# A graph-attention layer on one core: scores laid out by heads, range middles and masks moved to ScalarE, a pair of tiles in single VectorE instructions, and two other orders

### Which function is being tuned?

```python
mask = adj.astype(jnp.float32) + jnp.eye(n, dtype=jnp.float32)
q = (h @ Wq.T + bq).reshape(n, N_HEADS, D_K)
k = (h @ Wk.T + bk).reshape(n, N_HEADS, D_K)
v = (h @ Wv.T + bv).reshape(n, N_HEADS, D_K)
scores = jnp.einsum('nhd,mhd->hnm', q, k) / jnp.sqrt(jnp.float32(D_K))
scores = jnp.where(mask[None, :, :] == 0, jnp.float32(-1000000000.0), scores)
attn = jax.nn.softmax(scores, axis=-1)
ctx = jnp.einsum('hnm,mhd->nhd', attn, v).reshape(n, D_MODEL)
attn_out = ctx @ Wo.T + bo
h1 = _layer_norm(h + attn_out, ln1_g, ln1_b)
ff = jax.nn.relu(h1 @ W1.T + b1) @ W2.T + b2
h2 = _layer_norm(h1 + ff, ln2_g, ln2_b)
```

### What does the change do?

The scores of a step, before stored slot by slot with the 8 heads innermost, are stored head by head with the slots innermost, in the steps and in tile 0; the columns that the small matmuls (`ell_pe`) carry are ordered in the same way. For a pair of tiles, the tiles' own rows (product, reduction, weighting) are one instruction for both where there were two; the normalized weights of those rows go to a new tile, `own_p`. The mask's last step (`-MISSING * m + MISSING`) and the middles and starts of the ranges (`starts_dve`) are made by ACT; only tile 0's middles stay on DVE. At step 11 `norm_probs_dve` stands ahead of tile 0's maximum and subtraction, and on ACT the feed-forward evictions `dense(2)` stand ahead of tile 0's exponential. In the last two steps ACT's `dense(2)` stands behind the edge exponentials, and one gain and bias on GpSimd stand after the loop.

```diff
--- before.py
+++ after.py
...
+        def own_weights(q):
+
+            return own_p[:, 0:q.T * q.own * HEADS].rearrange("p (t s h) -> p t s h", t=q.T, h=HEADS)
+
         def score_tiles(q):
-            return scores[:, 0:q.T * q.S * HEADS].rearrange("p (t s h) -> p t s h", t=q.T, h=HEADS)
+
+            return scores[:, 0:q.T * q.S * HEADS].rearrange("p (t h s) -> p t h s", t=q.T, h=HEADS)
 
         def unit_scores(q, lo, hi):
 
-            all_units = score_tiles(q)[:, :, 1:, :]
+            all_units = score_tiles(q)[:, :, :, 1:]
             if q.nu == 1:
-                return all_units[:, :, lo:hi, :]
-            return all_units[:, 0, :, :].rearrange("p (u r) h -> p u r h", r=q.room)[:, :, lo:hi, :]
+                return all_units[:, :, :, lo:hi]
+            return all_units[:, 0, :, :].rearrange("p h (u r) -> p u h r", r=q.room)[:, :, :, lo:hi]
 
         def mask_units(q):
...
             nc.vector.scalar_tensor_tensor(m, hit, 0.0, m, ALU.is_gt, ALU.mult).then_inc(mask_link, 1)
-            dve.wait_ge(mask_link, 4 * q.p + 3)
-            nc.vector.tensor_scalar(m, m, -MISSING, MISSING, ALU.mult, ALU.add).then_inc(mask_link, 1)
-
-        def starts_dve(dve, q):
-
-            first = ps[:, SMALL, 0:q.U]
+
+        def starts0_dve(dve):
+
+            q = TILE0
             dve.wait_ge(starts_ps, q.p + 1)
-            nc.vector.scalar_tensor_tensor(units(neg_mids, q), first, 2.0, units(spill, q), ALU.mult, ALU.subtract)
-            nc.vector.tensor_copy(lists(q)[:, :, q.room], first).then_inc(starts_ready, 1)
+            nc.vector.scalar_tensor_tensor(units(mids, q), ps[:, SMALL, 0:q.U], -2.0, units(spill, q), ALU.mult, ALU.add
+                                           ).then_inc(starts_ready, 1)
 
         def rt_dve(dve, q):
-            dve.wait_ge(distance, q.p + 1)
+            dve.wait_ge(distance, 2 * q.p + 1)
...
             dve.wait_ge(edge_scores, q.b + 1)
-            dst = spread(q).rearrange("p u (k h) -> p u k h", h=HEADS)
-            nc.vector.tensor_tensor(dst, hot(q).unsqueeze(3).to_broadcast([P, q.U, q.k, HEADS]),
-                                    s_edge[:, 0:q.U, :].unsqueeze(2).to_broadcast([P, q.U, q.k, HEADS]), ALU.mult
+            dst = spread(q).rearrange("p u (h k) -> p u h k", h=HEADS)
+            nc.vector.tensor_tensor(dst, hot(q).unsqueeze(2).to_broadcast([P, q.U, HEADS, q.k]),
+                                    s_edge[:, 0:q.U, :].unsqueeze(3).to_broadcast([P, q.U, HEADS, q.k]), ALU.mult
                                     ).then_inc(spread_ready, 1)
 
...
-            for ti in range(q.T):
-                keys = own_slots(q, ti)[:, :, 0:D]
-                last = nc.vector.tensor_tensor(keys, keys, q_own[q.par][:, ti:ti + 1, :].to_broadcast([P, q.own, D]), ALU.mult)
-            last.then_inc(own_product, 1)
+            keys = slots[q.par][:, 0:q.T * q.own, 0:D].rearrange("p (t s) d -> p t s d", t=q.T)
+            nc.vector.tensor_tensor(keys, keys, q_own[q.par][:, 0:q.T, :].unsqueeze(2).to_broadcast([P, q.T, q.own, D]), ALU.mult
+                                    ).then_inc(own_product, 1)
             dve.wait_ge(own_product, q.b + 1)
             wait(dve, own_weighted, q.b)
-            for ti in range(q.T):
-                keys = own_slots(q, ti)[:, :, 0:D].rearrange("p s (h d) -> p s h d", d=DK)
-                to = score_tiles(q)[:, ti]
-                if q.nu == 1:
-                    last = nc.vector.tensor_reduce(to[:, 0:q.own, :], keys, AX_X, ALU.add)
-                else:
-                    last = nc.vector.tensor_reduce(to[:, 0, :], keys[:, 0], AX_X, ALU.add)
-                    if q.A:
-                        last = nc.vector.tensor_reduce(unit_scores(q, 0, 1)[:, :, 0, :], keys[:, 1:], AX_X, ALU.add)
+            if q.nu == 1:
+                last = nc.vector.tensor_reduce(score_tiles(q)[:, :, :, 0:q.own].rearrange("p t h s -> p t s h"),
+                                               keys.rearrange("p t s (h d) -> p t s h d", d=DK), AX_X, ALU.add)
+            else:
+                keys = keys[:, 0].rearrange("p s (h d) -> p s h d", d=DK)
+                last = nc.vector.tensor_reduce(score_tiles(q)[:, 0, :, 0], keys[:, 0], AX_X, ALU.add)
+                if q.A:
+                    last = nc.vector.tensor_reduce(unit_scores(q, 0, 1)[:, :, :, 0], keys[:, 1:], AX_X, ALU.add)
...
-            dve.wait_ge(mask_link, 4 * q.p + 4)
+            dve.wait_ge(mask_ready, q.p + 1)
...
             if q.A:
                 own = unit_scores(q, 0, q.A)
-                m = mask_units(q)[:, :, 0:q.A].unsqueeze(3).to_broadcast([P, q.U, q.A, HEADS])
+                m = mask_units(q)[:, :, 0:q.A].unsqueeze(2).to_broadcast([P, q.U, HEADS, q.A])
                 nc.vector.tensor_tensor(own, own, m, ALU.add)
             for i, us in enumerate(q.rounds):
                 dve.wait_ge(ell_ps, done + i + 1)
                 n = len(us)
                 u = slice(us[0], us[0] + n)
-                src = ps[:, ELL + i % 2, 0:n * q.k * HEADS].rearrange("p (u k h) -> p u k h", k=q.k, h=HEADS)
-                m = mask_units(q)[:, u, q.A:].unsqueeze(3).to_broadcast([P, n, q.k, HEADS])
+                src = ps[:, ELL + i % 2, 0:n * q.k * HEADS].rearrange("p (u h k) -> p u h k", k=q.k, h=HEADS)
+                m = mask_units(q)[:, u, q.A:].unsqueeze(2).to_broadcast([P, n, HEADS, q.k])
                 nc.vector.tensor_tensor(unit_scores(q, q.A, q.room)[:, u], src, m, ALU.add).then_inc(ell_taken, 1)
             dve.wait_ge(ell_taken, done + len(q.rounds))
             wait(dve, tr_ps, q.b)
             s = score_tiles(q)
             tops = top_rec[:, 0:q.T, 0:HEADS]
-            nc.vector.tensor_reduce(tops, s.rearrange("p t s h -> p t h s"), AX_X, ALU.max).then_inc(top_ready, 1)
+            nc.vector.tensor_reduce(tops, s, AX_X, ALU.max).then_inc(top_ready, 1)
             dve.wait_ge(top_ready, q.b + 1)
-            nc.vector.tensor_tensor(s, s, tops.unsqueeze(2).to_broadcast([P, q.T, q.S, HEADS]), ALU.subtract).then_inc(below_ready, 1)
+            nc.vector.tensor_tensor(s, s, tops.unsqueeze(3).to_broadcast([P, q.T, HEADS, q.S]), ALU.subtract).then_inc(below_ready, 1)
...
             sums = total_p[:, 0:q.T, :]
             rec = top_rec[:, 0:q.T, HEADS:]
-            nc.vector.tensor_reduce(sums, s.rearrange("p t s h -> p t h s"), AX_X, ALU.add).then_inc(total_ready, 1)
+            nc.vector.tensor_reduce(sums, s, AX_X, ALU.add).then_inc(total_ready, 1)
             dve.wait_ge(total_ready, q.b + 1)
             nc.vector.reciprocal(rec, sums).then_inc(recip_ready, 1)
             dve.wait_ge(recip_ready, q.b + 1)
             if q.nu == 1:
-                own = s[:, :, 0:q.own, :]
-                last = nc.vector.tensor_tensor(own, own, rec.unsqueeze(2).to_broadcast([P, q.T, q.own, HEADS]), ALU.mult)
+                last = nc.vector.tensor_tensor(own_weights(q).rearrange("p t s h -> p t h s"), s[:, :, :, 0:q.own],
+                                               rec.unsqueeze(3).to_broadcast([P, q.T, HEADS, q.own]), ALU.mult)
             else:
-                own = s[:, 0, 0:1, :]
-                last = nc.vector.tensor_tensor(own, own, rec[:, 0:1, :], ALU.mult)
+                own = s[:, 0, :, 0]
+                last = nc.vector.tensor_tensor(own, own, rec[:, 0, :], ALU.mult)
                 if q.A:
-                    own = unit_scores(q, 0, 1)[:, :, 0, :]
+                    own = unit_scores(q, 0, 1)[:, :, :, 0]
                     last = nc.vector.tensor_tensor(own, own, rec.to_broadcast([P, q.U, HEADS]), ALU.mult)
...
         def own_sum_dve(dve, q):
 
             dve.wait_ge(own_probs, q.b + 1)
-            for ti in range(q.T):
-                v = own_slots(q, ti)[:, :, D:].rearrange("p s (h d) -> p s h d", d=DK)
-                if q.nu == 1:
-                    p = score_tiles(q)[:, ti, 0:q.own, :]
-                    last = nc.vector.tensor_tensor(v, v, p.unsqueeze(3).to_broadcast([P, q.own, HEADS, DK]), ALU.mult)
-                else:
-                    p = score_tiles(q)[:, ti, 0:1, :]
-                    last = nc.vector.tensor_tensor(v[:, 0:1], v[:, 0:1], p.unsqueeze(3).to_broadcast([P, 1, HEADS, DK]), ALU.mult)
-                    if q.A:
-                        p = unit_scores(q, 0, 1)[:, :, 0, :]
-                        last = nc.vector.tensor_tensor(v[:, 1:], v[:, 1:], p.unsqueeze(3).to_broadcast([P, q.U, HEADS, DK]), ALU.mult)
+            v = slots[q.par][:, 0:q.T * q.own, D:].rearrange("p s (h d) -> p s h d", d=DK)
+            if q.nu == 1:
+                p = own_weights(q).rearrange("p t s h -> p (t s) h")
...
         def slots0():
 
-            return scores0[:].rearrange("p (s h) -> p s h", h=HEADS)
+            return scores0[:].rearrange("p (h s) -> p h s", h=HEADS)
...
         def lists_pe(pe, q):
             pe.wait_ge(rt_ready, q.p + 1)
-            pe.wait_ge(starts_ready, q.p + 1)
+            pe.wait_ge(distance, 2 * q.p + 2)
...
         def distance_act(act, q):
+
```

(88 more changed lines are left out.)

14 lines of the change are left out of this document (7 added, 7 removed).

### What does the profiler show before the change?

The page is one execution under the profiler, slowest core; times in us unless marked ns, Lnnn a source line. Parts: engine busy times, 40 slices in busy tenths (PEclk is TensorE's granted clock), DMA queues, the critical chain, the costliest instruction groups (busy, mean ns, idle before and its releaser), DMA issues.

```text
span 591.5 us, 7596 instructions
## 1 busy us (share of the span) xinstructions
PE 504.6 (85%) x2434; PEld 400.8 (68%) x2434; DVE 469.7 (79%) x1161; ACT 168.5 (28%) x355; POOL 241.8 (41%) x365
## 2 busy tenths in 40 slices
PE   3999897875899988989798989589878788789995
PEld 3888796865578657846774776278645677458884
DVE  0788989999899999999999997966898898571103
ACT  0111132212422441251234225321522123432340
POOL 6111066334442566556355434313455635431133
PEclk9999999988899999998998999887978799899998
DMA  8999679997996899697867666225658832410011
GB/s 294 418 420 412 248 238 383 425 413 299 366 333 240 295 319 351 209 387 270 302 223 301 207 236 229 79 64 192 194 193 273 283 100 81 150 36 1 1 36 39
DMA packets 39227, 141.08 MB, mean 238 GB/s; under 512 B 4872, under 2 KB 15368, under 8 KB 35088
## 3 DMA queue, kind: packets, MB, share of 16 engines
q1 hardware_dynamic: 24336, 95.16, 42.9%
q0 software_dynamic: 13328, 43.55, 21.5%
q10 hardware_dynamic: 1520, 1.85, 0.9%
HBM read 123.74 MB, written 16.80 MB: 238 GB/s over the span
## 4 chain that ended last, share of the span: by engine, by line
DVE 43%; PE 34%; issue 10%; DMA 5%; POOL 4%; ACT 3%; POOLq 0%; another core or an unknown queue 0%; ACTq 0%; DVEq 0%; SPq 0%
DVE found L489 12%; PE ps L1012 8%; PE ps L1605 7%; PE ps L1025 6%; PE ps L992 4%; DVE stats L1079 3%; DVE slots L590 2%; PE ps L980 2%; DVE slots L660 2%; DVE slots L673 2%; DMA work<-q_table,row_of 2%; DMA q_table<-slots 2%; PE ps L813 2%; DVE s_edge L577 1%; DVE work L541 1%
## 5 line engine op out<-in xcount | busy, mean ns | idle before, releaser
L489 DVE FIND_INDEX8 found<-ones,adj_buf 128x8 uint32<-128x4105 int32 (+5 forms) x40 | 138.7, 3467 | 0.0
L1012 PE MATMUL ps<-xT_all,w 128*128 128x512 f32 (+1 forms) x288 | 127.4, 590 | 6.7 <-ACT xT_all L1059 6.4
L1025 PE MATMUL ps<-w,xT_all 128*128 128x256 f32 x512 | 121.8, 393 | 2.2 <-issue 1.7
L1025 PEld LDWEIGHTS ps<-w,xT_all 128*128 128x128 f32 x512 | 98.5, 198 | 16.0 <-issue 2.1
L1012 PEld LDWEIGHTS ps<-xT_all,w 128*128 128x128 f32 x288 | 56.6, 205 | 54.3 <-issue 44.4
L940 POOL DMA_INDIRECT slots<-kv_table,col_of x54 | 56.4, 1044 | 41.8 <-DVE col_of L557 24.8
L1605 PE MATMUL ps<-early,xT_all 128*128 128x256 f32 x256 | 58.2, 390 | 9.3 <-DMA xT_all<-in_xT 9.3
L1059 ACT ACTIVATE xT_all<-ps,col_table 128x512 f32<-128x512 f32 (+1 forms) x72 | 45.8, 641 | 65.4 <-PE ps L1012 57.5
L1605 PEld LDWEIGHTS ps<-early,xT_all 128*128 128x128 f32 x256 | 49.9, 196 | 16.3 <-issue 9.3
L1079 DVE BATCH_NORM_STATS2 stats<-ps 128x6 f32<-128x256 f32 x62 | 22.3, 419 | 42.4 <-PE ps L980 42.4
L1118 POOL TENSOR_TENSOR rstd<-mv,eps_col 128x4 f32<-128x4 f32 (+1 forms) x17 | 4.9, 288 | 107.6 <-DVE mv L1085 106.8
(11 more groups left out here) (171 smaller groups left out, 862.1 us busy)
## 6 DMA issues: line engine op xcount, KB each, us to landing
adj_buf<-in_adj SPq DMA_DIRECT2D x31, 2048.0 KB
xT_all<-in_xT SPq DMA_DIRECT2D x15, 512.0 KB, 21.9
kv_table<-slots POOLq DMA_DIRECT2D x7, 1024.0 KB, 11.7
slots<-kv_table SPq DMA_DIRECT2D x12, 512.0 KB
q_table<-slots POOLq DMA_DIRECT2D x16, 256.0 KB
out_dram<-early SPq DMA_DIRECT2D x7, 512.0 KB
q_own<-q_table SPq DMA_DIRECT2D x12, 256.0 KB
slots<-in_adj SPq DMA_DIRECT2D x1, 2048.0 KB, 24.8
```

Source lines behind the costliest of these rows:

```text
L489: last = nc.vector.max_index(dst, ones8[:], part)
L1012: last = nc.tensor.matmul(ps[:, q["bank"] + f % 2, 0:q["g"] * P], w1[:, k, f * P:(f + 1) * P], q["h1T"][:, k, :], start=(k == 0), stop=(k ...
L1025: nc.tensor.matmul(to, q["ffT"][:, f, j * P:(j + 1) * P], w2[:, f, :], start=(f == 0), stop=False)
```

### How long did it take before?

| what | before |
|---|---|
| median of 3 runs | 596.11 us |
| the profiled execution's own time | 593.72 us |
| its span | 591.5 us |
| PE busy | 504.6 us (85%), 2434 instructions |
| DVE busy | 469.7 us (79%), 1161 instructions |
| ACT busy | 168.5 us (28%), 355 instructions |
| POOL busy | 241.8 us (41%), 365 instructions |
| chain that ended last, by engine | DVE 43%, PE 34%, issue 10%, DMA 5%, POOL 4%, ACT 3% |
| mean granted TensorE clock | 0.944 of full speed |

### What was predicted before the run?

DVE was taken to set the pace from about 60 to 370 us, PE close behind. 10 us from DVE's work and waits plus 4 us from the orders took 596 to 582, called 584 us, 8 in 10 between 576 and 592.

### Faster or slower?

Run time went down by 2.5%.

The kernel after took 581.83 us (median of 4, 580.64 to 584.00) against 597.14 us (median of 4, 595.28 to 598.72) for the kernel before: a ratio of 0.9749, 95% interval 0.9705 to 0.9793, 15 us less. The profiled execution took 582.23 us, with a span of 580.4 us where that of before was 591.5 us. So the two traces show 11.1 us of the gain; the profiled execution of before, 593.7 us, was a quick one of its kind. Of the experiments, the medians take in every execution and the ratios do not, which is why the two can differ: for the kernel with middles and masks back on DVE the ratio leaves out one execution of 587.58 us, 1.6% above the quickest.

What follows compares the result with a forecast made beforehand.

Steps and rivals of the forecast that it cites:

- Reductions over slots that lie 8 elements apart: Score reductions on DVE: by heads, 2.7 us less for tile 0's two, near 4 us in all for 38 in 19 steps.
- One instruction for a pair: Own rows on DVE: each saves a fixed cost of some 0.07 us; three kinds in 12 steps, 2.5 us.
- The mask and the middles on ACT: Work leaving DVE: 3.5 us for the mask's last step (17, about 0.2 us each with wait), 2 us for middles and starts.
- the 3 us of waiting: DVE ahead of the middles: 3 us of its 8.6 us wait for PE goes, as own rows' products can run meanwhile.
- the way to a slower kernel: ACT works in order: masks and middles behind evictions hold DVE 1 us each step; with dearer head-major writes, 602 us; slower 0.04.
- The other half of that way: Head-major writes with short runs cost more than the strided reads did; part of the 602 us case.
- The orders at step 11: PE stood 6.4 us for an eviction ACT held behind tile 0's exponential; new orders remove most, counted as 4 us.
- How much of DVE's gain becomes time: DVE loses some 18 us, 10 us becoming kernel time, the rest going to PE, gathers and idle time near the end.
- The end hardly moves: The end after 530 us is PE's matmuls and was said to hardly move.

### Why was the prediction right, and where a step of it was not?

The forecast was 584 us (576 to 592), faster, as DVE sets the pace up to about 370 us and loses work. It took 581.83 us against 597.14 us.

**The main cause is less work on DVE, and the largest part of that is the layout by heads.** In the 18 steps that DVE paces, its work fell by 14.4 us and the steps by 13.1 us. With the layout by slots put back alone, this work grew by 6.6 us and the kernel took 590.3 us (ratio 0.9875, 0.9819 to 0.993, where the kernel after has 0.9749, 0.9705 to 0.9793); with the layout by heads alone in the kernel before, the work fell by 6.8 us and the time by 4.1 us (ratio 0.9932, 0.9889 to 0.9974). The other DVE parts' shares, 5.4 us for middles, starts and masks on ACT and 2.35 us for the pairs, are shown as work; their shares of the time are not.

- **Reductions over slots that lie 8 elements apart** were said to cost 2.7 us too much in tile 0 and near 4 us in the steps, by comparing 3.38 us for 1,800 elements with the 2.03 us of an elementwise pass. They fell to 2.03 and 2.01 us in tile 0, and from 413 to 303 ns and from 405 to 295 ns in the steps of 144 elements. The reductions by themselves cost 7.0 us less; 6.6 us were measured in all, since the instruction that makes the own weights rose from 192 to 215 ns (eight of them) and from 208 to 246 ns (four). Between the two sizes an element costs (3382 - 413) / 1656 = 1.79 ns when apart, and (2028 - 303) / 1656 = 1.04 ns when adjacent. The Trainium skill, "Vector Engine (DVE) Microarchitecture Reference", section "Measured stream behaviour on trn2", gives 1.73 ns an element where one source hops 4 KiB at every element and 1.054 ns where the elements come in adjacent runs. Those are figures for another operation and a longer hop; the 1.79 and 1.04 ns of these reductions, with a hop of 8 elements, come near them.
- **One instruction for a pair** was put at 0.07 us each and 2.5 us in all, against 2.35 us of work with the pairs cut in two. In the traces two products of 768 elements took 1.82 us and one of 1,536 took 1.75 us, which is the 0.07 us. It does not follow from the two rows that the forecast named: 0.949 us for 768 elements and 2.033 us for 1,800 are 1.05 ns an element and leave 0.14 us beside them, twice as much, as two in a row overlap (two of 768 elements took 1.82 us and not twice 0.949, 1.90 us). The same section of the Trainium skill gives about 75 ns for an instruction beyond its elements, after overlap in the queue; the trace agrees. In the kernel's time it could not be resolved: with the pairs cut in two the executions ran from 581.82 to 592.87 us.
- **The mask and the middles on ACT** were put at 3.5 and 2 us of work, and 5.4 us together were measured as work. With this work back on DVE the ratio was 0.9744 against 0.9749, no difference.
- **The step that failed was the 3 us of waiting that the same move was to win**, of the 8.6 us that DVE had stood for PE ahead of the middles (from which the distances are computed). The wait moved and did not shrink: DVE stood 16.4 us ahead of comparing the distances, where before it had stood 8.6 us ahead of the middles and 5.0 us here. ACT makes the middles in its program's place, behind feed-forward evictions. In step 11 PE began the starts of the ranges, from which the middles are made, at 360.28 us, but ACT's program had four more instructions of the feed-forward block ahead of the middles, and for the last of them, an eviction, it waited 1.03 us itself. DVE stood 4.8 us, as these timelines of PE, ACT and DVE in the kernel after show:

```profile
360.28 0.28 PE L773 MATMUL ps<-spill,minus_before 128*128 128x2 f32 x2
...
361.07 1.32 ACT L1070 ACTIVATE early<-xT_all,col_table 128x512 f32<-128x512 f32 x2
362.42 0.69 ACT L1078 ACTIVATE xT_all<-ps,col_table 128x512 f32<-128x512 f32 x1
364.14 0.69 ACT L1078 ACTIVATE xT_all<-ps,col_table 128x512 f32<-128x512 f32 x1 [1.03 <-PE ps L1031]
364.72 0.41 ACT L872 ACTIVATE mids<-ps,spill 128x1 f32<-128x1 f32 x2
365.16 0.69 ACT L877 ACTIVATE work<-edge_mid,mids 128x128 f32<-128x128 f32 x2
...
365.89 0.48 DVE L547 TENSOR_SCALAR work<-work,spill 128x128 f32<-128x128 f32 x2 [4.79 <-ACT idx_all L879]
```

  With this work back on DVE, the two waits came to 10.5 us and the 18 steps took 3.0 us more, for 5.4 us more work. Over all eight traces, DVE stood 15.4 to 18.8 us where ACT made the middles and 10.5 to 13.6 us where DVE did: instead of 3 us won, some 2 to 8 us were lost there; over all of DVE's waits in the 18 steps the loss was 2.4 us (35.7 us against 33.3 us with the work back on DVE). The forecast had named middles stuck behind ACT's evictions as the way to a slower kernel: they did get stuck, and it cost a part of the gain. The other half of that way, dearer writes by heads, came to some 0.3 us for the own weights.
- **The orders at step 11** (on DVE the step's normalization ahead of tile 0's maximum, on ACT the feed-forward evictions ahead of tile 0's exponential) were put at 4 us, for a stall of 6.4 us of PE. With both undone, PE's stall came back at 5.0 us, and steps 11 and 12 took 3.7 us more; the median was 3.5 us higher. The stall did not lengthen step 11 itself, which DVE paces (27.7 us with it, 28.2 us without); the difference lies in step 12, where DVE's waits ahead of comparing the distances and of making the lists were 7.2 us with both undone and 2.9 us without. But put alone into the kernel before they made no difference in time (ratio 1.0009, 0.9967 to 1.0051), though the same two steps were 2.9 us shorter in its trace. Whether they are worth their 3 to 4 us in the time of the kernel stays open: the traces hint at it twice, the times can't show it.
- **How much of DVE's gain becomes time** was put at 10 us of 18 us. In the traces the 18 steps gave 13.1 us, orders included, and the stretch before them 0.7 us; from step 18 on 2.6 us were given back. Less the 3.7 us of the orders, that is some 9 us (an estimate, from single traces) for 14.4 us less work. So the 10 us came near with two errors in it that offset each other: DVE gained no waiting time, and more of its work became time than was said (9 of 14.4 us, where 10 of 18 us was said). That the total came near is in part luck. "The end hardly moves" holds for PE: its twelve matmuls of step 17 began 11.5 us sooner than before, and its last matmuls 11.1 us sooner. DVE alone was 13.7 us ahead at step 18, and the part of its lead that PE did not share bought nothing. The twelve matmuls, in the kernel before and in the kernel after:

```profile
513.33 8.05 PE L1012 MATMUL ps<-xT_all,w 128*128 128x512 f32 x12
...
501.87 8.38 PE L1031 MATMUL ps<-xT_all,w 128*128 128x512 f32 x12
```

  Twelve such matmuls take 5.4 us in step 11 at a granted clock of 1.00 and 8.4 us here at a mean of 0.64, so mostly at the lower level: PE had stood 1.7 and 2.0 us for DVE just before. They took 8.05 us in the kernel before, so the change did not bring this slow stretch; it left it where it was.
- The traces show 11.1 us and the timed executions 15 us. The rest is no larger than the scatter described below; no experiment took it apart.

### What carries over to other kernels?

Lay out what is reduced so that the reduced index is innermost, and pay for it in the small writes: here 40 reductions a launch gave 6.6 us of work, writes paid, on the engine that sets the pace. Work moved to an idle engine is only free if that engine's program reaches it in time; look at what stands ahead of it there, and put it where its inputs arrive. And cut a trace into steps and split each into work and waits before judging a part: the work of three parts added up to 14.4 us within 0.1 us, while of their times only the layout's stood clear of the scatter.

### What did the runs show of the hardware?

One kernel's executions scatter with the granted clock of TensorE. Over 19 executions of the kernel before on one chip the time ran from 592.09 us (mean clock 0.945) to 601.01 us (0.931); a straight line through them falls by 4.9 us for 0.01 of clock. The kernel after had 0.946 to 0.952. That does not say which causes which. At 262 us in the trace of after, PE stood 2.3 us for DVE, its granted clock was 0.50 in the 1.9 us behind that and 0.69 over the next twelve feed-forward matmuls, and these took 7.7 us where the twelve of step 11 took 5.4 us. DVE then waited 2.35 us for the small matmuls behind them:

```profile
262.36 1.03 PE L780 MATMUL ps<-idx_all,work 128*128 128x8 f32 x4 [2.31 <-DVE work L547]
263.24 1.20 PE L839 MATMUL ps<-slots,work 128*128 128x128 f32 x4
264.23 7.66 PE L1031 MATMUL ps<-xT_all,w 128*128 128x512 f32 x12
271.73 0.51 PE L800 MATMUL ps<-top_rec,work 128*128 128x16 f32 x4
```

By "TensorE: Matmul & The Clock Gate" of the Trainium skill, section "What's actually happening", the array runs at 1.2 or 2.4 GHz and activity is what releases the lower level; the slow stretches behind PE's waits agree. But a wait of this length does not always bring one. In the kernel with the orders of step 11 undone, whose program is the same up to there, PE stood 2.30 us in the same place, the granted clock stayed at 1.00 (240 to 300 us), and the same twelve matmuls took 5.3 us:

```profile
262.86 0.61 PE L780 MATMUL ps<-idx_all,work 128*128 128x8 f32 x4 [2.30 <-issue]
263.33 0.69 PE L839 MATMUL ps<-slots,work 128*128 128x128 f32 x4
263.86 5.32 PE L1031 MATMUL ps<-xT_all,w 128*128 128x512 f32 x12
```

So a gain of 1 or 2 us on DVE can be taken back in the same step by a slower PE, or not, from one execution to the next: this step, step 7, was 27.1 us long in the trace of after and 24.8 us in that of the kernel with the orders undone, with nearly the same DVE work (24.7 and 24.8 us).
